# Norm sums, the own half, the router's choice and four last division steps moved between the engines of an 8-core decoder layer

## The edit

The norm's mean and squares of the first norm leave VectorE: ACT reads each 128x256 tile twice with an accumulating output, and GpSimd (POOL) adds epsilon. The own half is selected on PE, as a product with an identity scaled by 0 or 1. Three mixes of batch 2 go from VectorE to ACT and POOL. Four of the eight last Newton steps become `refine` on ACT (2 - check) and a product on POOL. Units 0 to 5 are gated by VectorE from the bank and multiplied on POOL. The router's choice compares all pairs of scores and counts who is ahead, in place of two maxima with ties; the counts of tokens are summed apart, ahead of the weights. The last batch's router sums are made with tokens on partitions, without copy and transpose. The first batch's shifted x is read from a padded tile instead of being loaded, and the weights of the projections are loaded in halves. PE gets more matmuls at the start and idle ones in the tail. The lists of all engines are reordered.

```diff
-WARM_UP = 12
+WARM_UP = 18
+SPARE = (6, 12, 6)
...
+        POOL_NEWTON = ((0, 0), (1, 0), (2, 0), (3, 0))
+        POOL_UNITS = (0, 1, 2, 3, 4, 5)
         MIXES = (0, 2, 1)
-        def mix_count(b, m):
-            return b * KVR + MIXES.index(m) + 1
+        POOL_MIXES = ((2, 0), (2, 2), (2, 1), (3, 0), (3, 2), (3, 1))
...
-            load_x(0)
-            load_w(1)
-            load_w(2)
+            for i in (0, 2):
+                sync.dma_start(x_in(0, i), x_turned[0, :, i * T:(i + 1) * T]).then_inc(in_x[0][i], 16)
+            load_w(2, 0)
+            load_w(1, 0)
+            load_w(0, 1)
+            load_w(2, 1)
+            load_w(1, 1)
             load_x(1)
...
+            def newton(b, j):
+                p = b % PARITY
+                pool.wait_ge(refined, POOL_NEWTON.index((b, j)) + 1)
+                pool.wait_ge(estimate_done, at(b, j))
+                pool.tensor_tensor(ekv[:, p, j, :], er[:, p, j, :], ekv[:, p, j, :], ALU.mult).then_inc(z_pool, 1)
...
+                pool.wait_ge(squared, (b + 1) * NT)
+                pool.tensor_scalar(veps[:, p, :], row_squares[:, p, :], 1.0 / C, EPS, ALU.mult, ALU.add)\
+                    .then_inc(moments_done, 1)
...
-            def gate_up_product(u):
-                pool.wait_ge(pair_done, 2 * (u + 1))
-                pool.tensor_tensor(pair[:, u % 2, 0, :], pair[:, u % 2, 0, :], pair[:, u % 2, 1, :], ALU.mult)\
-                    .then_inc(product_done, 1)
+            def hide(u):
+                pool.wait_ge(up_done, POOL_UNITS.index(u) + 1)
+                pool.wait_ge(gated_done, u + 1)
+                if u >= 2:
+                    pool.wait_ge(y_ready, u - 1)
+                pool.tensor_tensor(hidden[:, u % 2, :], gated[:, u % 2, :], half_up[:, u % 2, :], ALU.mult)\
+                    .then_inc(h_pool, 1)
...
+            def refine(b, j):
+                p = b % PARITY
+                act.wait_ge(check_done, at(b, j))
+                A.activation(er[:, p, j, :], er[:, p, j, :], ACT.Copy, bias=2.0, scale=-1.0).then_inc(refined, 1)
+            def row_sums(b):
+                p = b % PARITY
+                if b >= PARITY:
+                    act.wait_ge(turned, at(b - PARITY, JT - 1))
+                for n in range(NT):
+                    if n % 2 == 0:
+                        act.wait_ge(wo_done, b * NT + n + 2)
+                    A.activation(x1[:, p, n, :], norm_tile(wo_banks[n // 2], n), ACT.Copy,
+                                 accum_out=row_sum[:, p, n:n + 1]).then_inc(summed, 1)
+            def negate_mean(b):
+                p = b % PARITY
+                act.wait_ge(summed, (b + 1) * NT)
+                A.activation(neg_mean[:, p, :], row_sum[:, p, :], ACT.Copy, scale=-1.0 / C).then_inc(mean_done, 1)
+            def square_rows(b):
+                p = b % PARITY
+                act.wait_ge(mean_done, b + 1)
+                for n in range(NT):
+                    A.activation(x1[:, p, n, :], norm_tile(wo_banks[n // 2], n), ACT.Square,
+                                 bias=neg_mean[:, p, n:n + 1], accum_out=row_squares[:, p, n:n + 1]).then_inc(squared, 1)
...
+            def split_halves():
+                act.wait_ge(in_gate, 48)
+                act.wait_ge(pool_consts, N_POOL_CONSTS)
+                for i in range(OT):
+                    A.activation(half_ident[:, i, :], ident[:, :], ACT.Copy, scale=half[:, i:i + 1]).then_inc(halves_ready, 1)
...
+            def last_margin():
+                pe.wait_ge(dve_consts, 2)
+                pe.wait_ge(sums_kept, B - 1)
+                for n in range(NT):
+                    pe.matmul(last_rows[:, n, :], ones[:, :], margin[:, :], start=n == 0, stop=False, skip_group_check=True)
+            def last_logits(j):
+                p = (B - 1) % PARITY
+                pe.wait_ge(r2_done, at(B - 1, j))
+                for n in range(NT):
+                    pe.matmul(last_rows[:, n, :], xek[:, p, j, n * P:(n + 1) * P], router[:, j, 0:RC],
+                              start=False, stop=False, skip_group_check=True)
+            def last_squares(j):
+                p = (B - 1) % PARITY
+                pe.wait_ge(sq_done, at(B - 1, j))
+                for n in range(NT):
+                    last = pe.matmul(last_rows[:, n, :], xenk[:, p, j, n * P:(n + 1) * P], squares_col[:, 0:RC],
+                                     start=False, stop=j == JT - 1, skip_group_check=True)
+                if j == JT - 1:
+                    last.then_inc(routed, 1)
...
             def own_turn():
-                pe.wait_ge(own_done, 1)
+                pe.wait_ge(halves_ready, OT)
+                pe.wait_ge(r2_done, at(0, JT - 1))
                 x1_used(1, 0)
                 for t in range(OT):
                     for j in range(JT):
-                        last = pe.transpose(wo_banks[0][:, t * C + j * P:t * C + (j + 1) * P],
-                                            own[:, j, t * P:(t + 1) * P], ident[:, :])
+                        for i in range(OT):
+                            tokens = slice(i * OWN + t * P, i * OWN + (t + 1) * P)
+                            last = pe.matmul(wo_banks[0][:, t * C + j * P:t * C + (j + 1) * P], xek[:, 0, j, tokens],
+                                             half_ident[:, i, :], start=t == 0 and j == 0 and i == 0, stop=i == OT - 1,
+                                             skip_group_check=True)
...
+            def spare(i):
+                if i == 0:
+                    pe.wait_ge(*hidden_at(U - 1))
+                    pe.wait_ge(*hidden_at(U - 2))
+                for _ in range(SPARE[i]):
+                    pe.matmul(kvr_banks[0][:, 0:P], ident[:, :], ones[:, :], start=True, stop=True)
...
-                V.scalar_tensor_tensor(mixed[:, p, m, :], apart[:, p, :], vec[:, 4 + m, 0:1], x_in(b, 1),
-                                       ALU.mult, ALU.add).then_inc(mixed_done, 1)
+                factor, base = (minus_mix[:, m:m + 1], x_in(0, 0)) if b == 0 else (vec[:, 4 + m, 0:1], x_in(b, 1))
+                V.scalar_tensor_tensor(mixed[:, p, m, :], apart[:, p, :], factor, base, ALU.mult, ALU.add)\
...
-            def norm(b):
-                p = b % PARITY
-                for n in range(NT):
-                    if n % 2 == 0:
-                        dve.wait_ge(wo_done, b * NT + n + 2)
-                    V.bn_stats(stats[:, p, n, :], norm_tile(wo_banks[n // 2], n)).then_inc(bn_done, 1)
-                dve.wait_ge(bn_done, (b + 1) * NT)
-                for n in range(NT):
-                    last = V.bn_aggr(mv[:, p, n, :], stats[:, p, n, :])
-                last.then_inc(aggr_done, 1)
-                dve.wait_ge(aggr_done, b + 1)
-                V.tensor_scalar(neg_mean[:, p, :], mv[:, p, :, 0], -1.0, None, ALU.mult)
-                V.tensor_scalar(veps[:, p, :], mv[:, p, :, 1], EPS, None, ALU.add).then_inc(moments_done, 1)
...
-            def own_select():
-                dve.wait_ge(in_gate, 48)
-                dve.wait_ge(r2_done, at(0, JT - 1))
-                V.tensor_scalar(own[:, :, :], xek[:, 0, :, 0:OWN], half[:, 0:1], None, ALU.mult).then_inc(own_half, 1)
-                dve.wait_ge(own_half, 1)
-                V.scalar_tensor_tensor(own[:, :, :], xek[:, 0, :, OWN:T], half[:, 1:2], own[:, :, :],
-                                       ALU.mult, ALU.add).then_inc(own_done, 1)
...
+            def compare(i):
+                tiles, n = tiles_of(i)
                 chose(i, 1)
-                V.reciprocal(score[:, tiles, :], score[:, tiles, :]).then_inc(choice, 1)
-            def find_best(i):
-                tiles, spread = of_round(i)
+                mine = inverse_score[:, tiles, :].rearrange("p n (e o) -> p n e o", o=1).broadcast_to([P, n, E, E])
+                others = inverse_score[:, tiles, :].rearrange("p n (o f) -> p n o f", o=1).broadcast_to([P, n, E, E])
+                V.tensor_tensor(beaten[:, tiles, :, :], mine, others, ALU.subtract).then_inc(choice, 1)
+                V.reciprocal(score[:, tiles, :], inverse_score[:, tiles, :]).then_inc(choice, 1)
+            def count_better(i):
+                tiles, n = tiles_of(i)
                 chose(i, 2)
-                V.tensor_reduce(best[:, tiles], score[:, tiles, :], AX.X, ALU.max).then_inc(choice, 1)
-                chose(i, 3)
-                V.tensor_tensor(first[:, tiles, :], score[:, tiles, :], spread(best), ALU.is_equal).then_inc(choice, 1)
-            def first_of_best(i):
-                tiles, spread = of_round(i)
+                V.tensor_tensor(beaten[:, tiles, :, :].rearrange("p n e f -> p n (e f)"),
+                                beaten[:, tiles, :, :].rearrange("p n e f -> p n (e f)"),
+                                ties[:, :, :].rearrange("p e f -> p (e f)").rearrange("p (o q) -> p o q", o=1)
+                                .broadcast_to([P, n, E * E]), ALU.is_gt).then_inc(choice, 1)
                 chose(i, 4)
```

(110 more changed lines are left out.)

539 lines of the change are left out of this document (267 added, 272 removed).

## The computation

```python
x = _layernorm(x + attn(x))      # k, v, r from mixes of x and x shifted by one token
#   step: out = (a + exp(u + k) * v) / (b + exp(u + k));  a = a*exp(w) + exp(k)*v;  b = b*exp(w) + exp(k)
#   attn = (sigmoid(r) * out) @ Wo.T
x = _layernorm(x + xattn(x, ctx))
#   step: out = A + exp(u + k) * (v * Bm + max(t - 1, 0));  A = ed*A + exp(k)*v;  Bm = eg*Bm + exp(-k)
scores = sigmoid(xf @ gate_w.T + lb_bias)
topw, topi = top_k(scores, 2);  topw = topw / (topw.sum(-1) + 1e-08)
for e in range(8):
    m = topi == e
    wmean = (topw * m).sum() / max(m.sum(), 1)        # over all 2048 tokens
    out += where(m.any(-1), mlp_e(xf) * wmean, 0)
out = _layernorm(x + out + shared_mlp(x))
```

## Baseline

| | before |
|---|---|
| median of 3 runs | 145.56 us (145.36 to 146.07) |
| span of the profiled execution, slowest core | 144.7 us (cores 140.2 to 144.7) |
| that execution's own time | recorded as its span alone, 144.7 us, which lies 0.9 us under the median |
| busy | PE 116.0, PEld 76.4, DVE 124.3, ACT 64.7, POOL 84.1 us |
| chain that ended last, by engine | DVE 52%, issue 16%, PE 14%, POOL 6%, DMA 5%, ACT 5% |
| the norm's groups on DVE beyond the rows below | aggregation L1018 1.5 us, veps L1022 0.6 us |
| own-half selection on DVE | L1077 0.5 us, L1079 1.6 us |
| gating on DVE | L1112 from `pair` 651 ns each x7, from the bank 419 ns each x3, L1098 414 ns each x3 |
| the start | DVE waits 5.7 us for x, and L1309 then takes 0.7 us |

### One profiled run, no edit

One profiled execution on the slowest core, in us unless ns is written; L12 is line 12 of the kernel. 1 busy time (PEld: TensorE's weight loads), 2 busy tenths in 40 slices (PEclk: granted clock), 3 DMA queues, 4 the chain that ended last, 5 costly groups with the idle time before them and its releaser, 6 DMA issues.

```text
span 144.7 us, 1806 instructions; the slowest of 8 cores (140.2 to 144.7 us)
## 1 busy us (share of the span) xinstructions
PE 116.0 (80%) x534; PEld 76.4 (53%) x534; DVE 124.3 (86%) x253; ACT 64.7 (45%) x139; POOL 84.1 (58%) x82
## 2 busy tenths in 40 slices
PE   7739999997968999549969799979495885696680
PEld 7734443356425674134438588848383753474550
DVE  0160999999999999999999999999997999998952
ACT  3101223508339441175686378541795254433600
POOL 7203129352977999959699687699499380200011
PEclk9986999999999999995999999999969999999867
DMA  4898999993000003000000004000000000000002
GB/s 111 181 275 243 282 316 333 348 311 142 7 0 0 0 0 122 23 2 2 0 0 0 5 0 147 0 0 5 0 0 0 0 0 0 5 0 2 0 0 72
DMA packets 4809, 10.61 MB, mean 73 GB/s; under 512 B 1088, under 2 KB 2368, under 8 KB 4416
## 3 DMA queue, kind: packets, MB, share of 16 engines
q1 hardware_dynamic: 4384, 10.24, 23.0%
q10 hardware_dynamic: 416, 0.27, 0.9%
HBM read 10.24 MB, written 0.26 MB: 73 GB/s over the span
## 4 chain that ended last, share of the span: by engine, by line
DVE 52%; issue 16%; PE 14%; POOL 6%; DMA 5%; ACT 5%; SPq 1%; POOLq 1%; DVEq 0%; ACTq 0%
DVE bank L953 12%; DMA x<-x_turned 5%; PE bank L694 4%; PE bank L696 4%; DVE xsb L953 3%; ACT x L490 3%; DVE er L997 3%; DVE ekv L1006 3%; DVE ekv L971 3%; DVE ekv L988 2%; DVE mixed L941 2%; DVE bank L982 2%; PE bank L806 2%; DVE xek L1063 2%; DVE stats L1015 2%
## 5 line engine op out<-in xcount | busy, mean ns | idle before, releaser
L694 PE MATMUL bank<-x,wk 128*128 128x512 f32 x48 | 26.2, 630 | 0.3
L696 PE MATMUL bank<-mixed,wk 128*128 128x512 f32 x48 | 26.0, 625 | 0.0
L806 PE MATMUL bank<-x_turned,gu 128*128 128x256 f32 x80 | 20.0, 402 | 1.4 <-DVE ekv L971 1.1
L806 PEld LDWEIGHTS bank<-x_turned,gu 128*128 128x128 f32 x80 | 15.7, 203 | 4.9 <-issue 2.0
L696 PEld LDWEIGHTS bank<-mixed,wk 128*128 128x128 f32 x48 | 9.7, 202 | 12.3 <-issue 12.3
L728 PE MATMUL bank<-wo,ekv 128*128 128x256 f32 x64 | 14.7, 380 | 0.7 <-DVE ekv L1006 0.7
L476 ACT ACTIVATE inv<-er 128x512 f32<-128x512 f32 x8 | 5.0, 629 | 22.6 <-DVE er L997 22.6
L953 DVE TENSOR_TENSOR_SCAN bank<-bank,ek 128x512 f32<-128x512 f32 x8 | 9.8, 1228 | 5.5 <-ACT ek L456 5.1
L694 PEld LDWEIGHTS bank<-x,wk 128*128 128x128 f32 x48 | 8.9, 200 | 10.2 <-issue 8.1
L299 POOL TENSOR_TENSOR er<-er,inv 128x512 f32<-128x512 f32 x8 | 11.0, 1383 | 5.6 <-ACT inv L482 5.6
L728 PEld LDWEIGHTS bank<-wo,ekv 128*128 128x128 f32 x64 | 11.8, 190 | 3.0 <-issue 1.6
(11 more groups left out here) (152 smaller groups left out, 259.6 us busy)
## 6 DMA issues: line engine op xcount, KB each, us to landing
x<-x_turned SPq DMA_DIRECT2D x12, 256.0 KB, 8.0
gu<-gate_up SPq DMA_DIRECT2D x1, 2560.0 KB, 16.9
ctx<-ctx_turned SPq DMA_DIRECT2D x4, 512.0 KB, 5.7
dn<-down SPq DMA_DIRECT2D x1, 1280.0 KB, 19.8
wk<-w_kvr SPq DMA_DIRECT2D x2, 256.0 KB, 8.7
wk<-w_kvr ACTq DMA_DIRECT2D x1, 256.0 KB, 6.9
wo<-w_o SPq DMA_DIRECT2D x1, 256.0 KB, 8.1
out<-total SPq DMA_DIRECT2D x2, 128.0 KB, 1.8
```

Of the source, the lines that this page charges most:

```text
L694: pe.matmul(bank[:, :], wk[:, m, 1, cols], x_in(b, 2), start=True, stop=False)
L696: pe.matmul(bank[:, :], wk[:, m, 0, cols], mixed[:, b % PARITY, m, :], start=False, stop=True)\
L806: last = pe.matmul(kvr_banks[u % 2][:, g * OWN:(g + 1) * OWN], gu[:, k, u, g, :], x2_turned[:, k, :], start=g == 0 and k == 0, stop=k == J ...
```

## On the chip

The kernel now needs 2.8% less time.

| | before | after |
|---|---|---|
| median, beside each other | 145.77 us (145.36 to 146.09, 6 runs) | 142.71 us (141.07 to 143.08, 6 runs) |
| ratio after to before | | 0.972 (95% interval 0.966 to 0.978) |
| span of the profiled execution, slowest core | 144.7 us | 139.3 us (cores 136.4 to 139.3); its own time 141.07 us |
| busy | PE 116.0, DVE 124.3, ACT 64.7, POOL 84.1 us | PE 126.5, DVE 110.0, ACT 82.1, POOL 90.5 us |
| chain that ended last | DVE 52%, PE 14% | PE 72%, DVE 14% |

Four of the six executions after had one die at a lower granted clock than the other; the ratio leaves them out. So the change made the kernel 2.8% faster, about 4 us, where 12.5 us were forecast. The same kernel was later run on another chip and took 155.25 us there, beside 146.63 us for the kernel before (ratio 1.06); the experiments explain why.

The account below looks back on a forecast made before the run. The prediction took VectorE (DVE) to bound the kernel, with gaps on PE, POOL and ACT. Its terms, middle, start and tail, summed as 145.6 - 9 - 2 - 1.5 = 133.1 us; it predicted 133 us, range 127.5 to 139.5.

Parts of the forecast that it names:

- The work taken off VectorE: Norm sums, own-half selection, three mixes, four last division steps and cheaper gating leave VectorE: about 19 us.
- What of it reaches the end: Between 20 and 120 us, only about 9 of the 19 us taken off VectorE come off the time.
- The start: Before the first projection: no wait for shifted x, eight transposes moved behind, an extra half-width difference; 2 us net gain.
- The tail: Last router round drops a copy and a transpose, one product replaces four operations after expert sums: about 1.5 us gain.
- ACT and POOL: Moved work should mostly fit there: ACT gets 32 passes, some 18 us; POOL seven, 9.7 us, coming near 93 us.
- The rival: Longer norm on in-order ACT delays exponentials about 3 us in each of four batches, VectorE starves: about 147 us; slower 0.03.

## Afterwards

### Why the prediction was wrong

The forecast was 133 us from 145.6; the changed kernel took 0.972 of the kernel before (0.966 to 0.978), about 4 us less instead of 12.5.

**The main cause: TensorE (PE) became the bound, at a granted clock of 0.81 where it works without a gap, and with work that the change itself gave it.** The prediction said that VectorE (DVE) bounds the kernel, which was right of the kernel before (DVE 52% of its chain), and that PE has gaps into which the rest fits, for which no sum was made. After the change PE works without a pause up to 57 us, the chain is PE 72% (14% before), and from 13 to 37 us its granted clock is 0.81, where it was 0.99 before: a pair of projection matmuls takes 1.05 us instead of 0.86. With zeros for the projections' weights, all else the same, the clock there stayed at 1.00 and the changed kernel came to 0.943 of the kernel before, while the same zeros in the kernel before were worth nothing (0.997, 0.993 to 1.001). So 0.943 / 0.997 = 0.946, measured on two chips, is what the change is worth without the 0.81, 7.9 us, or 137.9 us; the clock took back the rest, 0.972 against 0.946, some 3.8 us. Where the clock was 0.81 from 13 us to the end, on another chip, the changed kernel took 155.25 us and was 6% slower than the kernel before beside it (1.054 to 1.067), whose time hardly follows the clock. The gain of this change thus depends on the granted clock, and even its sign does.

The clock is not all of it. With only the new start put into the kernel before (the first x from a padded tile, weights in halves, more warm-up products), PE was as full at 0.81 (40.0 of 40 us from 20 to 60 us), and yet that program ended at 142.5 us, the changed one at 0.81 at 153.0 us. What differs is PE's own list, which the forecast left at nothing. Between the last output projection and the last batch's finished state PE is busy for 26.2 us after the change, and was for 19.3 us before it: 78 matmul records of the experts instead of 60 now stand there, and 24 more for the last batch's router sums. The own half takes PE 3.5 us at 0.81 as a product with a scaled identity, and took 0.7 us as a transpose. No run took this work or this order back alone, so how the loss divides between the clock and PE's added work stays open.

The Trainium skill, page "TensorE: Matmul & The Clock Gate", section "Part 1: The HAM clock gate (the "warmup" mystery)", describes a peak-current limiter that takes a whole die to 13/16 of the clock once three of its cores run dense matmuls, and that zero operands don't trip. The traces agree: 13/16 is 0.8125 and the rows show 0.81, it is neither of the two levels of 1.2 and 2.4 GHz, it came on all cores of both dies at 12 to 14 us, and the changed kernel's trace with zero weights has none of it. Two things fit less well. In some executions of the kernel before, cores of one die differed (0.81 and 0.95 on the mean), so that not the whole die was slowed for the same time; and with zeros and the norm back on VectorE five of six executions still had cores at 0.80 to 0.88. Why one chip held 0.81 to the end and the other let it go at 37 us, with PE as full as before, no run shows.

**The work taken off VectorE: right in size.** About 19 us were forecast. The durations of all its instructions fell from 137.8 to 118.2 us, by 19.6; its busy time, which counts overlapping records once, from 124.3 to 110.0. Some 5 us of the 19.6 were no work but waits inside long records (8.5 us before, 3.4 after; see the last section). The norm's 11.9 us of records and the own half's 2.1 went whole, the mixes fell from 7.9 to 4.5, the last steps from 6.5 to 4.6 (four instead of eight, but 1.15 us each instead of 0.82), the gating from 7.1 to 5.8. The router's choice took 10.2 us of records in both: three passes over 768 elements at 0.95 us each ate what the fewer steps saved.

**What of it reaches the end: the step that failed.** The forecast let 9 of the 19 us taken off VectorE come off the time. From the first projection to the last output projection the kernel before took 84.9 us, the changed one 84.7, and from there until the last batch's state is ready 26.0 and 28.0: the two together got 1.8 us longer. (Part of that is the slowest core's own: its clock was at half for 3 us in the second stretch, and six of the other cores took 25.5 to 26.4 us for it.) With zero weights they took 85.1 and 82.3 us, then 26.0 and 27.2: 1.6 us gained. (On the five cores whose clock was at half for about 3 instead of 7 us around 56 to 63 us the first stretch took 79.8 to 80.8 us.) So even without the 0.81 most of what was forecast is missing: PE still has the larger share of the chain there, 47% to VectorE's 27%.

**The start: right in kind, larger in the trace.** Two us net were forecast. The first projection starts 3.9 us earlier (6.7 against 10.7 us), and the kernel before with the new start alone was 2.3 us faster (ratio 0.984, 0.978 to 0.990).

**The tail: the forecast part was right, and as much again came that was not forecast.** 1.5 us were forecast, for fewer router steps in the last round. From the last batch's state to the start of the combining it took 12.9 us before and 11.2 after, 1.7 us less, with and without zero weights. The combining to the end fell too, from 10.2 to 8.7 us, for a reason that the forecast didn't speak of: the last eight products took 1.9 us instead of 3.2, as 24 idle products ahead of them, whose results nothing reads, keep the clock up. Without these, at zero weights, the clock was 0.51 from 120 to 130 us and the kernel likely 1.6 us slower (0.954 against 0.943, intervals just touching); at a clock of 0.81 leaving them out changed nothing (155.45 and 155.25 us).

The profiled executions differ by 5.4 us on the slowest core: 3.9 from the start, -1.8 from the middle, 1.7 from the router round and 1.5 from the combining (rounded). The ratio of the runs gives about 4.

**ACT and POOL: they had room, as forecast.** The norm's passes on ACT cost 19.8 us of records with the reads of their sums, against 18 forecast, and POOL came to 90.5 us, against 93. The rival, that the norm on an in-order ACT holds back the rest for about 147 us (its own 4 x 3 us on top of 133 would give 145), fell: with the norm back on VectorE the kernel got slower, not faster, by about 7 us at 0.81 (162.44 against 155.25 us, two chips) and by 5.5 us at the lifted clock (143.99 against 138.50 us, one execution). This also bounds the main cause: I had expected the norm's place to matter by less than 1.5 us once PE is the bound, and that was wrong. So taking the norm off VectorE did pay, and other parts of the change must have given much of it back. PE waits for what VectorE makes: with the norm on VectorE it waited at once for the normalised rows for 2.7 us at 0.81 and for 4.6 us at the lifted clock, where the longest such wait of the changed kernel is 1.4 us. The places I gave the norm in the list were not tuned, so what of the 5.5 us is work and what is order stays open.

### What to carry to other kernels

When work leaves the busiest engine, add up what the next one must do in the same stretch, here PE at 9.2 of 10 us between 20 and 60 us before the change, add what the change and its new order put on that engine, and take the sum at the clock that it will be granted when its gaps are closed. The kernel before hardly noticed TensorE's clock (145.5 to 147.7 us at 0.81 to 0.83, 145.4 to 146.1 at 0.93 to 0.96); the changed one, bound by TensorE, did (141 to 143 us and 155 us for the same program), so compare variants only beside a control on the same chip, and read the clock of every run first. Replacing the weights by zeros is a cheap way to see what a schedule is worth apart from the clock of 0.81, as long as the clock of every execution is read there too.

### What the runs showed of the hardware

A granted clock of 0.81, between the levels of 1.2 and 2.4 GHz, appeared in stretches of unbroken projections and stretched a pair of 128x512 float32 matmuls from 0.86 to 1.05 us. On the first chip it lasted from 13 to 37 us on the slowest core and to 32 us on a core of the other die, and came back on the slowest core for shorter stretches (rows at 0.81 from 41.5 to 45, 53 to 60, 77 to 80 and 95 to 100 us); on another chip it lasted from 13 us to the end of the same program, but for stretches at half. When the stationary operand of the projections was zero it didn't show in the changed kernel's trace, but with the norm back on VectorE cores of five of six executions had a mean clock of 0.80 to 0.88.

An accumulating pass of ACT over 128x256 leaves a second record of 0.20 us behind a pass of 0.38 to 0.47 us.

A VectorE instruction that starts while GpSimd is at work can get a long record that ends only after GpSimd's instruction. The last Newton steps on VectorE took 1.15 us each on the mean after the change and 0.82 before, with the same shape: they are 0.67 us long alone, and the two long ones after the change, 1.77 and 1.44 us, began during an instruction of GpSimd and ended 0.55 us behind its end. On all eight cores of both profiles every VectorE record more than 0.15 us over the shortest of its kind (92 before, 42 after) has such an instruction of GpSimd under its start.
